# Closing step of a GAT layer: own products with 32-column weights in column groups, turned back into the bank of the crossing edges

## The edit

The own products swap their operands: `Wl` (128 rows by 32 columns) becomes the stationary side, and the turned rows move (125 columns). Each block of a group writes to its own 32 partitions of one bank. ScalarE copies that bank, and a product with the identity turns it back, as the first product of the bank to which the crossing edges are then added; the zero product goes. A group's turn is split into two PSUM banks by half, with a copy for each. The attention shift of the next group is computed ahead of need, VectorE adds a group three groups behind, and the sums run four behind. The loads of gamma and beta go behind the other loads and are waited for where they are used.

```diff
-            for k in range(K):
-                act.wait_ge(s["shifted"], k + 1)
-                act.activation(alpha[...], alpha[...], ACT.Exp).then_inc(s["own_made"], 1)
-                if k >= 1:
-                    copy_own(k - 1)
-            copy_own(K - 1)
+            def copy_own(k):
+                held = len(parts[k])
+                after(act, s["own_projected"], k - 1)
+                for half in range(2):
+                    act.wait_ge(s["own_turned"], 2 * k + half + 1)
+                    act.activation(own_t[k % 2][:, half, 0:held, :], ps_t[half][:, 0:held, 0:PN], ACT.Copy).then_inc(s["own_copied"], 1)
+            def copy_back(k):
+                rows = len(parts[k]) * D
+                act.wait_ge(s["own_projected"], k + 1)
+                after(act, s["own_back"], k - 1)
+                act.activation(own_f[k % 2][0:rows, :], ps_f[k % 2][0:rows, 0:PN], ACT.Copy).then_inc(s["back_copied"], 1)
...
+            raise_(0)
             for k in range(K):
+                if k + 1 < K:
+                    raise_(k + 1)
+                copy_own(k)
+                if k >= 1:
+                    copy_back(k - 1)
+            copy_back(K - 1)
...
-            def add(k):
-                pe.matmul(ps_y[k % 2][:, 0:held, :], zero[:, 0:PN], zero[:, 0:held * D], start=True, stop=False)
-                for x, b in enumerate(parts[k]):
-                    pe.matmul(ps_y[k % 2][:, x, :], m.cross_t[:, b, :], edge[:, :], start=False, stop=False)
-                pe.wait_ge(s["own_copied"], k + 1)
-                for x in range(held):
-                    for half in range(2):
-                        last = pe.matmul(ps_y[k % 2][:, x, :], own_t[k % 2][:, 2 * x + half, 0:PN], wo[:, half, :],
-                                         start=False, stop=(half == 1 and x == held - 1))
+            def project(k):
+                pe.wait_ge(s["own_copied"], 2 * k + 2)
+                after(pe, s["back_copied"], k - 1)
+                for half in range(2):
+                    for x in range(len(parts[k])):
+                        last = pe.matmul(ps_f[k % 2][32 * x:32 * x + 32, 0:PN], wo[:, half, :], own_t[k % 2][:, half, x, :],
+                                         start=(half == 0), stop=(half == 1))
+            def back(k):
+                pe.wait_ge(s["back_copied"], k + 1)
+                after(pe, s["y_ready"], k - 1)
+                pe.matmul(ps_y[k % 2][:, 0:held, :], own_f[k % 2][0:32 * held, :], m.ident[0:32 * held, 0:32 * held], start=True, stop=False)
+                for x, b in enumerate(parts[k]):
+                    last = pe.matmul(ps_y[k % 2][:, x, :], m.cross_t[:, b, :], edge[:, :], start=False, stop=(x == held - 1))
...
-            for k in range(K):
-                turn(k)
-                if k >= 1:
-                    add(k - 1)
-                if k >= 2:
-                    sum_up(k - 2)
+            for k in range(K + 2):
+                if k < K:
+                    turn(k)
+                if 0 <= k - 2:
+                    back(k - 2)
+                if 0 <= k - 1 < K:
+                    project(k - 1)
+                if k >= 4:
+                    sum_up(k - 4)
...
             for k in range(K):
                 own_part(k)
-                if k >= 1:
-                    finish(k - 1)
-                if k == 1 and more:
+                if k + 1 < K:
+                    shift(k + 1)
+                if k >= 3:
+                    finish(k - 3)
+                if k == 2 and more:
                     make_weights(dve, g, w, s, step)
-            finish(K - 1)
+            for k in range(K - 3, K):
+                finish(k)
```

More of the change, by code:

```diff
@@ L1870, in gat_close_step @@
         sb, ps = st.sb, st.ps
-        s = st.sems("edge_loaded", "w_loaded", *[f"rows_gathered{k}" for k in range(K)], "zero_made", "chain", "shifted", "own_made",
-                    "own_weighed", "own_turned", "own_copied", "own_used", "y_ready", "mean_out", "squared", "var_out", "bn_var", "bn_std",
-                    "weights_loaded", "others_loaded", "lb_ready", "lb_made")
+        s = st.sems("edge_loaded", "w_loaded", "norm_loaded", *[f"rows_gathered{k}" for k in range(K)], "chain", "shifted", "own_made",
+                    "own_weighed", "own_turned", "own_copied", "own_projected", "back_copied", "own_back", "y_ready", "mean_out", "squared",
+                    "var_out", "bn_var", "bn_std", "weights_loaded", "others_loaded", "lb_ready", "lb_made")
         edge = sb("edge", [R - 1, D])
-        zero = sb("zero", [1, GB * D])
         bl = sb("bl", [PN, H * D])
@@ L1880, in gat_close_step @@
         own = [sb(f"own{k}", [PN, GB, H, D]) for k in range(2)]
-        own_t = [sb(f"own_t{k}", [128, 2 * GB, 128]) for k in range(2)]
+        own_t = [sb(f"own_t{k}", [128, 2, GB, PN]) for k in range(2)]
+        own_f = [sb(f"own_f{k}", [128, PN]) for k in range(2)]
         y, sq = sb("y", [PN, BN, D]), sb("sq", [PN, BN, D])
         mean, rstd = sb("mean", [PN, D]), sb("rstd", [PN, D])
-        ps_t = [ps(f"t{k}", [128, 2 * GB, 128]) for k in range(2)]
+        ps_t = [ps(f"t{half}", [128, GB, 128]) for half in range(2)]
+        ps_f = [ps(f"f{k}", [128, 128]) for k in range(2)]
         ps_y = [ps(f"y{k}", [PN, GB, D]) for k in range(2)]
@@ L1899, in _ @@
                 sp.dma_start(wo[32 * h:32 * h + 32, :, :], a.Wl[layer].rearrange("d (t h f) -> h d t f", t=2, h=4)[h]).then_inc(s["w_loaded"], 16)
-            for to, v in ((gamma, a.bng), (beta, a.bnb)):
-                sp.dma_start(to[:, :], v[layer].partition_broadcast(PN)).then_inc(s["w_loaded"], 16)
             if more:
                 load_weights(sp, a, g, w, s, layer + 1)
+            for to, v in ((gamma, a.bng), (beta, a.bnb)):
+                sp.dma_start(to[:, :], v[layer].partition_broadcast(PN)).then_inc(s["norm_loaded"], 16)
         @block.gpsimd
@@ L1914, in _, with raise_ @@
         def _(act):
+            def raise_(k):
+                act.wait_ge(s["shifted"], k + 1)
+                act.activation(alpha[:, blocks_of(k), :], alpha[:, blocks_of(k), :], ACT.Exp).then_inc(s["own_made"], 1)
             def copy_own(k):
[L1916 to L1919, removed]
+                held = len(parts[k])
[8 more added lines that the diff above has]
+                act.activation(own_f[k % 2][0:rows, :], ps_f[k % 2][0:rows, 0:PN], ACT.Copy).then_inc(s["back_copied"], 1)
             if more:
                 load_other_weights(act, a, g, w, s, layer + 1)
+            raise_(0)
             for k in range(K):
-                act.wait_ge(s["shifted"], k + 1)
-                act.activation(alpha[:, blocks_of(k), :], alpha[:, blocks_of(k), :], ACT.Exp).then_inc(s["own_made"], 1)
+                if k + 1 < K:
+                    raise_(k + 1)
+                copy_own(k)
                 if k >= 1:
-                    copy_own(k - 1)
-            copy_own(K - 1)
+                    copy_back(k - 1)
+            copy_back(K - 1)
             act.wait_ge(s["bn_var"], 1)
@@ L1935, in turn @@
                 pe.wait_ge(s["own_weighed"], k + 1)
-                after(pe, s["own_copied"], k - 1)
-                for x in range(len(parts[k])):
-                    for half in range(2):
-                        last = pe.transpose(ps_t[k % 2][:, 2 * x + half, 0:PN],
+                for half in range(2):
+                    after(pe, s["own_copied"], 2 * (k - 1) + half + 1)
+                    for x in range(len(parts[k])):
+                        last = pe.transpose(ps_t[half][:, x, 0:PN],
@@ L1940, in turn @@
                                             own[k % 2][:, x, 4 * half:4 * half + 4, :].rearrange("p h f -> p (h f)"), m.ident[0:PN, 0:PN])
-                last.then_inc(s["own_turned"], 1)
-            def add(k):
+                    last.then_inc(s["own_turned"], 1)
+            def project(k):
+                pe.wait_ge(s["own_copied"], 2 * k + 2)
+                after(pe, s["back_copied"], k - 1)
+                for half in range(2):
+                    for x in range(len(parts[k])):
+                        last = pe.matmul(ps_f[k % 2][32 * x:32 * x + 32, 0:PN], wo[:, half, :], own_t[k % 2][:, half, x, :],
+                                         start=(half == 0), stop=(half == 1))
+                last.then_inc(s["own_projected"], 1)
@@ L1949, in add @@
-                pe.wait_ge(s["own_copied"], k + 1)
-                for x in range(held):
-                    for half in range(2):
-                        last = pe.matmul(ps_y[k % 2][:, x, :], own_t[k % 2][:, 2 * x + half, 0:PN], wo[:, half, :],
-                                         start=False, stop=(half == 1 and x == held - 1))
-                last.then_inc(s["own_used"], 1)
+                    last = pe.matmul(ps_y[k % 2][:, x, :], m.cross_t[:, b, :], edge[:, :], start=False, stop=(x == held - 1))
@@ L1956, in sum_up @@
+                last.then_inc(s["own_back"], 1)
             def sum_up(k):
@@ L1960, in sum_up @@
```

(33 more changed lines are left out.)

## What the kernel has to compute

```python
def gatv2_layer(x, Wl, bl, Wr, br, att, bias, src, dst, n):
    xl = (x @ Wl + bl).reshape(n, H, C)          # H = 8, C = 32
    ...
    alpha = p / (denom[dst] + 1e-16)
    out = jax.ops.segment_sum(xl[src] * alpha[:, :, None], dst, num_segments=n)
    return out.mean(axis=1) + bias
...
h1 = gatv2_layer(x, Wl[0], bl[0], Wr[0], br[0], att[0], conv_bias[0], src, dst, n)
x = batchnorm_train(jax.nn.leaky_relu(h1, 0.01) + x, bn_gamma[0], bn_beta[0])
...
h3 = gatv2_layer(x, Wl[2], bl[2], Wr[2], br[2], att[2], conv_bias[2], src, dst, n)
x = batchnorm_train(h3 + x, bn_gamma[2], bn_beta[2])
```

## Where the time went without the edit

| | |
|---|---|
| time, median of 3 runs | 5440.54 us (5437.29 to 5441.84) |
| profiled execution: its time, its span | 5445.35 us, 5443.6 us |
| TensorE busy, of the span | 4185.9 us (77%) |
| VectorE busy | 2873.9 us (53%) |
| GpSimd busy | 2972.5 us (55%) |
| ScalarE busy | 1309.2 us (24%) |
| first layer's close: first gather, first reduction of the mean | 1493.53 us, 1576.01 us |

### Its profile

How to read it: one execution, slowest core, us unless ns; L and a number is a source line. 1 busy time by engine, 2 the same in 40 slices (tenths; PEclk the granted TensorE clock), 3 DMA queues, 4 the chain that set the end, 5 groups by cost and what they waited for, 6 DMA issues and landing times. The chain is left out here.

```text
span 5443.6 us, 76397 instructions
## 1 busy us (share of the span) xinstructions
PE 4185.9 (77%) x28496; PEld 2007.0 (37%) x28496; DVE 2873.9 (53%) x5736; ACT 1309.2 (24%) x2338; POOL 2972.5 (55%) x3001
## 2 busy tenths in 40 slices
PE   4477538868877877967886956999959789598795
PEld 3132214432254432353442342333324334344343
DVE  7343145556534556634546636888845355255353
ACT  0021103346513345613345611121200000000000
POOL 0677227752237752237761237766347667476674
PEclk9999569989968988968998957999979899699797
DMA  4243124422214421214431212222123234143341
GB/s 127 55 81 74 21 41 75 71 47 71 65 30 70 73 51 58 71 30 66 73 62 51 73 24 49 48 49 45 34 52 96 66 95 99 42 97 79 74 101 39
DMA packets 686215, 343.48 MB, mean 63 GB/s; under 512 B 517349, under 2 KB 609612, under 8 KB 684316
## 3 DMA queue, kind: packets, MB, share of 16 engines
q1 hardware_dynamic: 592854, 289.64, 21.5%
q0 software_dynamic: 90208, 47.12, 7.2%
q10 hardware_dynamic: 2790, 1.91, 0.1%
HBM read 225.28 MB, written 105.43 MB: 61 GB/s over the span
## 5 line engine op out<-in xcount | busy, mean ns | idle before, releaser
L2678 PE MATMUL tag_hop_ps_p<-tag_hop_mask,tag_pick_table 125*128 125x512 bf16 x4368 | 985.3, 382 | 153.7 <-DVE tag_hop_mask L2617 153.7
L2594 POOL DMA_INDIRECT tag_hop_rows<-node_table,src_ids x832 | 857.3, 1030 | 361.2 <-issue 261.8
L1185 POOL DMA_INDIRECT gat_scores_rows<-node_table,src_ids x912 | 867.9, 952 | 297.9 <-issue 276.7
L2678 PEld LDWEIGHTS tag_hop_ps_p<-tag_hop_mask,tag_pick_table 125*128 125x128 bf16 x4368 | 425.3, 98 | 675.7 <-issue 209.4
L1856 POOL TENSOR_TENSOR gat_messages_weighted<-gat_messages_wide,gat_messages_y 128x512 f32<-128x512 f32 x156 | 198.2, 1271 | 719.2 <-ACT gat_messages_wide L1813 719.2
L2201 POOL DMA_INDIRECT equi_edges_rows<-node_table,src_ids x416 | 410.5, 987 | 181.6 <-issue 123.3
L1202 ACT ACTIVATE gat_scores_bent<-gat_scores_ps_u,gat_bsum 128x512 f32<-128x512 f32 x624 | 378.0, 688 | 423.9 <-PE gat_scores_ps_u L1287 423.9
L1760 DVE TENSOR_TENSOR gat_messages_weighted<-gat_messages_ps_a,gat_messages_y 128x512 f32<-128x512 f32 x468 | 310.4, 684 | 256.8 <-PE gat_messages_ps_a L1699 249.6
L2399 DVE TENSOR_TENSOR equi_edges_prod<-equi_edges_ps_g,equi_edges_hidden 128x1024 f32<-128x1024 f32 x312 | 366.0, 1215 | 113.5 <-PE equi_edges_ps_g L2315 110.0
L1274 PE MATMUL gat_scores_ps_p<-gat_scores_mask,gat_scores_table 125*128 125x512 bf16 x1512 | 356.4, 384 | 0.0
L2724 ACT ACTIVATE tag_hop_ob<-tag_hop_ps_s 128x512 f32<-128x512 f32 x104 | 62.1, 597 | 1221.2 <-PE tag_hop_ps_s L2703 1218.8
(11 more groups left out here) (529 smaller groups left out, 6389.1 us busy)
## 6 DMA issues: line engine op xcount, KB each, us to landing
tag_hop_plc<-place_natural SPq DMA_DIRECT2D x52, 512.0 KB
sums_dram<-tag_hop_ob SPq DMA_DIRECT2D x104, 256.0 KB
tag_hop_grp<-group_natural SPq DMA_DIRECT2D x52, 500.0 KB
gat_sums<-gat_messages_ob SPq DMA_DIRECT2D x78, 320.0 KB
gat_scores_starts<-starts_dram SPq DMA_DIRECT2D x78, 256.0 KB
gat_values<-gat_scores_xs SPq DMA_DIRECT2D x78, 256.0 KB
gat_messages_values<-gat_values SPq DMA_DIRECT2D x78, 256.0 KB
gat_scores_rows<-node_table,src_ids POOLq DMA_INDIRECT x912
```

The costliest lines, as they stand in the source:

```text
L1185: pool.indirect_dma_start(rows[x % DEEP][:, r, :], None, m.table, bass.IndirectOffsetOnAxis(ap=m.src[:, c * T + r:c * T + r + 1], axis=0))\
L2594: pool.indirect_dma_start(rows[i % 2][:, r, :], None, m.table, bass.IndirectOffsetOnAxis(ap=m.src[:, 2 * i * T + r:2 * i * T + r + 1], axi ...
L2678: last = pe.matmul(ps_p[:, q, :], table[:, v, b * 128:(b + 1) * 128], mask[b][:, q, :], start=(b == 0 and v == 0), stop=(b == G1 - 1 and v ...
```

## Measured

New time over old: 0.9867, so faster.

The changed kernel takes 5367.08 us (median of 4 runs, 5366.7 to 5371.9) where the kernel before took 5441.19 on the same chip: a ratio of 0.9867, 95% interval 0.985 to 0.9884, or 74.1 us less.

A forecast was written before the change was run, and what follows sets the result against it. The prediction took TensorE to set the pace in the step's steady part, at 5.5 us a group after the change. The mean starting 25 us earlier in each layer, 75 in all, gave 5366 us, range 5335 to 5396.

The forecast's parts named there:

- The mechanism: Steady part of the changed step: TensorE's 10.76 us round, 2.52 idle waiting for VectorE, becomes about 5.5 us of TensorE work.
- The work per group: TensorE's products for one group in the step: 5.5 us after the change, where about 8 were.
- The price of the own products: A group's own products with 32-column weights in four column groups: 1.0 us, scaled from the messages step, instead of 3.57.
- The lag: VectorE's adding of a group three groups behind should hide its part behind TensorE's work; no separate size given.
- 25 us a layer, 75 in all: Each layer's step reaches its mean near 1551 in place of 1576.01, three times over.
- a possible extra of 20 us: A rise of the granted clock from 0.50 in the unbroken tail would give perhaps 20 us more.
- The start: Early part of the step doesn't move: gathers issue until 1525.6, next layer's weights hold the fourth turn to about 1523.
- The price of column groups that don't overlap: Own products: if column groups didn't work at the same time, about 40 us would be lost again, leaving 5405.
- The way to slower: Scalar copies wait for the next group's gather, making nine 11 us rounds instead of seven: about 5480 us, slower 0.03.

## Afterwards

### Why the prediction was right

**The mechanism: right.** The prediction was that shorter own products and a looser order leave TensorE working without waits, about 5.5 us for a group. The main cause of the 74 us is that a group of the close passed through VectorE and TensorE one after the other, 10.76 us a round (from one group's first turn to the next's), and that the change both parts the two engines and shortens TensorE's share: 5.67 us a round, with TensorE working without a wait. Neither part does it alone. With the old own products put back in the new order a round took 8.02 us, and the kernel 5404.24 us; with the new products in the old order a round took 9.01 us, and the kernel 5403.44; with both 5367.08, against 5440 before. A round loses 2.74 us by the order, 1.75 by the products, 5.09 by both. In the closes the order gives 32.5 us, the products 28.3, both together 74.8; some 6 us of the last are a higher clock in the first layer. In the other two layers, all at the same clock, the parts make 21.1 and 18.4 us and both together 23.9 and 20.9. The timed medians don't show that difference: 35.8 and 36.6 us add up to 72.4, and both together gave 74.1. My reading of it, from the rows of a round: in the old order the new products bring a copy by ScalarE between two products, for which TensorE stands still 0.40 us in every round, and in the new order that copy runs beside TensorE's work.

**The work per group: right.** The prediction put TensorE at 5.5 us a group: 1.9 for the turn, 1.0 for the own products, 1.7 for the crossing ones, 0.45 each for the turning back and the sum. In the second layer the times from each of these rows to the next are, in the same order, 1.72, 0.99, 1.81, 0.57 and 0.58, together 5.67. The price of the own products, scaled from products of 512 columns in another step, came to 1.0; the row has 1.06.

**The lag: right.** That VectorE's work is hidden when it adds a group three groups behind is shown by the round without waits. With two groups a round took 6.94 us, with a wait of TensorE for VectorE in it, and the kernel 5376.36: about 3 us a layer at the same clock (63.17 against 59.53 in the second, 57.01 against 54.77 in the third), though in whole times the difference is not clear of the noise.

**25 us a layer, 75 in all: right in sum, not layer by layer.** The closes gave 30.1, 23.9 and 20.8 us. The third layer, which makes no weights, was only 75.62 us long before where the others were 83; the prediction took all three as one. The first gave more because of its clock, 53.06 us where the second layer with the same rows took 59.53; the prediction named the clock as a possible extra of 20 us and left it out of the sum. These two cancel: that the total came within 2 us is in part luck. The start did stay where it was: a turn still waits 5.9 us for the making of the weights, and starts 31.3 us into the close in place of 30.7. But the prediction took its time for this from the third turn of the kernel before, and in the changed kernel it is the fourth that waits there, because the weights are made one group later. From that turn to the mean were 52.4 us before, and are 27.4 now in the second layer (26 forecast) and 21.7 in the first, with the higher clock. How much of this the later making of the weights is worth by itself no run shows.

**The price of column groups that don't overlap: not borne out.** The prediction put it at 40 us, some 13 us a layer. With all four blocks of a group in one column group from the third group on, the product did grow, from 1.06 to 3.54 us at the clock of 0.50, so the four column groups do work at the same time. Four such groups in each layer would cost 30 us at that clock, by my estimate from the two rows. But the granted clock rose from 0.50 to 0.92 or more in every layer, and the kernel took 5354.14 us (ratio 0.9853 to the kernel before on its chip, where the changed kernel has 0.9867, intervals that overlap). The price took the clock as fixed, and the clock did not stay. What raised it is open: in the third layer it rose before the first longer product.

**The way to slower,** a full round trip for every group through ScalarE's copies, didn't happen: ScalarE's copies wait for the next group's gather only in the early half, where TensorE waits for the gathers too. Its 5480 us is also not what its terms give: two more rounds of 11 us in each of three layers are 66 us, which makes about 5506.

The Trainium skill, page "TensorEngine Tiling (Array Packing)", section "Performance Considerations", advises this very swap where the moving side has 32 columns: make the narrow operand stationary and use four column tiles. The trace agrees: 3.57 us before the swap, 1.06 after it in four column groups, and 3.54 in one column group, all at the same clock. The same section of the Trainium skill warns that the copy out of PSUM may become the limit after such a speedup. Here it did not: with three groups of lag TensorE has no wait for it, and in the old order TensorE waited 0.40 us a round.

### What to carry to other kernels

Where two engines take turns, read a round as a sum, and ask of each part of a change whether it takes a term out of the sum or makes the round the larger of two; then the parts can be worth more together than one by one (in a round here 5.09 us against 2.74 and 1.75), and a trial of one part alone says too little. A lag costs buffers, and it has to cover every hop of the new chain: with one group too few TensorE waited 1.06 us in a round that grew from 5.67 to 6.94. Look at the granted clock of a stretch before concluding from a time that a product's length doesn't matter.

### What the runs showed of the hardware

TensorE's clock in this step can stay at the lower level through a tail without waits, and rise in another execution of the same tail. In the changed kernel's first layer the granted clock, in stretches of one close:

```profile
1498.00:1534.00 36.00, 15.91 (x104) 13.30 (x105) 19.02 (x66) 6.03 (x17) 25.29 (x25) 0.50 0.22 32
1536.00:1543.00 7.00, 7.00 (x90) 6.02 (x89) 2.90 (x11) 2.39 (x8) 0.00 (x0) 0.96 0.00 0
1544.00:1550.00 6.00, 6.00 (x26) 4.99 (x25) 1.44 (x6) 1.55 (x2) 0.00 (x0) 0.50 0.00 0
```

It is at 1.2 GHz, goes to 2.4 for some 7 us and falls back, with TensorE busy throughout; in the second and third layers, whose tails have the same products, it stays at 0.50. With the own products sent to one column group it rose in all three layers and stayed up to the mean, in the third through waits of TensorE of 0.91 and 1.62 us. With the old own products in the new order TensorE was busy for all of 36.4 us of the second layer's close (2339.6 to 2376.0), and the clock stayed at 0.50. So a TensorE that the profile shows as busy doesn't settle the clock. What does was not found; a rise as in the first layer is worth about 6 us (53.06 against the second layer's 59.53).
